# A graph network's message layer: radial matmuls of 384 columns in six groups of tiles, and GpSimd's waits at tiles 2 and 10

**Profiler page.** How to read it: one execution, slowest core, us unless ns; L and a number is a source line. 1 busy time by engine, 2 the same in 40 slices (tenths; PEclk the granted TensorE clock), 3 DMA queues, 4 the chain that set the end, 5 groups by cost and what they waited for, 6 DMA issues and landing times.

```text
span 4229.2 us, 53012 instructions
## 1 busy us (share of the span) xinstructions
PE 3513.2 (83%) x17205; PEld 2236.2 (53%) x17205; DVE 3333.5 (79%) x3822; ACT 695.0 (16%) x1038; POOL 3072.9 (73%) x3050
## 2 busy tenths in 40 slices
PE   2988888898889897359989889989898998998873
PEld 1444444444444454346666666666666666665653
DVE  7877776767676777568988888889888888888875
ACT  0111111111111111011211212212211211212110
POOL 2777777777777776777777777777777777777747
PEclk9999999999999998569999999999999999999985
DMA  2111111111111111112222222222222222222211
GB/s 72 38 31 38 31 38 30 38 30 38 29 40 28 40 28 32 24 41 55 49 56 53 50 55 47 56 55 49 55 55 47 56 55 47 56 55 47 55 30 25
DMA packets 169733, 185.29 MB, mean 44 GB/s; under 512 B 57906, under 2 KB 136805, under 8 KB 163175
## 3 DMA queue, kind: packets, MB, share of 16 engines
q1 hardware_dynamic: 72486, 134.98, 11.3%
q0 software_dynamic: 97216, 49.97, 7.1%
HBM read 122.11 MB, written 62.61 MB: 44 GB/s over the span
## 4 chain that ended last, share of the span: by engine, by line
PE 21%; POOL 16%; issue 12%; DMA 5%; DVE 3%; POOLq 0%; DVEq 0%; ACT 0%
POOL got L557 14%; PE ps_m L794 9%; PE ps_r L821 7%; DMA got<-x_d,idx 5%; PE ps_r L823 3%; POOL hid L533 2%; PE ps_m L811 2%; DVE part L1360 1%; DVE x_room L1339 1%; DVE unit L1339 0%; PE ps_m L803 0%; DMA hid<-run_d,pos 0%; DVE runs L1174 0%; DVE prod L1389 0%; POOLq L552 0%
## 5 line engine op out<-in xcount | busy, mean ns | idle before, releaser
L557 POOL DMA_INDIRECT got<-x_d,idx x1568 | 1656.8, 1057 | 577.4 <-issue 520.7
L821 PE MATMUL ps_r<-wc,hid 128*128 128x256 f32 x3136 | 945.7, 383 | 42.7 <-DVE prod L1389 29.0
L823 PEld LDWEIGHTS ps_r<-wc,hid 128*128 128x128 f32 x3136 | 598.3, 191 | 81.8
L823 PE MATMUL ps_r<-wc,hid 128*128 128x128 f32 x3136 | 604.4, 275 | 0.0
L821 PEld LDWEIGHTS ps_r<-wc,hid 128*128 128x128 f32 x3136 | 497.0, 193 | 178.6 <-issue 108.3
L794 PE MATMUL ps_m<-x_room,ident 128*128 128x512 f32 x768 | 427.5, 697 | 148.3 <-DVE x_room L1339 148.3
L1381 DVE TENSOR_TENSOR prod<-ps_r,f_along 128x1024 f32<-128x1024 f32 x392 | 478.6, 1221 | 86.1 <-PE ps_r L823 58.1
L748 PE MATMUL ps_r<-rest_f,hid 128*128 128x448 bf16 x1372 | 512.7, 374 | 0.2
L748 PE MATMUL ps_r<-inv_len,hid 128*128 128x448 bf16 x1372 | 510.9, 372 | 0.0
L748 PE MATMUL ps_r<-w_sb,hid 128*128 128x448 bf16 x1372 | 509.4, 371 | 0.0
L510 POOL DMA_INDIRECT got<-in_x_dram,idx_deep x364 | 355.8, 978 | 183.8 <-issue 107.0
(11 more groups left out here) (191 smaller groups left out, 4785.4 us busy)
## 6 DMA issues: line engine op xcount, KB each, us to landing
run_d<-runs_t SPq DMA_DIRECT2D x196, 256.0 KB, 2.1
hid<-weight_t SPq DMA_DIRECT2D x98, 512.0 KB
got<-x_d,idx POOLq DMA_INDIRECT x1568
frame_d<-x_sb SPq DMA_DIRECT2D x7, 1008.0 KB, 4.1
frame<-frame_d SPq DMA_DIRECT2D x98, 72.0 KB
frame_b<-frame_d SPq DMA_DIRECT2D x98, 72.0 KB, 1.8
got<-in_x_dram,idx_deep POOLq DMA_INDIRECT x364, 2.3
f_along<-in_x_dram,idx_deep POOLq DMA_INDIRECT x364, 2.3
```

The lines of the kernel that those rows point to most:

```text
L557: pool.indirect_dma_start(got[k][:, t, :], None, x1_d, bass.IndirectOffsetOnAxis(ap=idx[k][:, t:t + 1], axis=0)).then_inc(got2_landed[k], 16)
L821: pe.matmul(ps_r[:, g % 2, t // 2, 256 * (t % 2):256 * (t % 2) + 256], h, wc[:, 0:256], start=True, stop=True)
L823: mm = pe.matmul(ps_r[:, g % 2, 2, 128 * t:128 * t + 128], h, wc[:, 256:384], start=True, stop=True)
```

**Timings so far.**

- time, median of 3 runs: 4228.58 us (4218.22 to 4234.15)
- profiled execution: its own time / span of its trace: 4231.21 / 4229.2 us
- TensorE busy: 3513.2 us (83%)
- VectorE busy: 3333.5 us (79%)
- GpSimd busy: 3072.9 us (73%)
- ScalarE busy: 695.0 us (16%)
- 2200 to 2600 us, in the message layer: TensorE / VectorE / GpSimd busy: 359.96 / 343.13 / 298.80 us of 400
- granted TensorE clock in that stretch: 0.95

**Task.**

```python
src, dst = (edge_index[0], edge_index[1])
R = jax.nn.relu(abs_distances[:, None] @ w1 + b1) @ w2 + b2     # E x 384, the radial weights
Y = spherical_harmonics(rel_vec)
Fj = features[src]                                              # E x 32: 8 scalars, 8 vectors
for i, (mo, lo) in enumerate(RS):                               # RS = [(8, 0), (8, 1)]
    for j, (mi, li) in enumerate(RS):
        ...
        acc = acc + _NORM[i] * jnp.einsum('euv,ef,evi,ofi->euo', Rb[..., k], Yf, Fb, C)
out = out.at[dst].add(msg)
...
x = _layernorm(x + _L0_gnn_ref(x, src, dst), axis=-1)
x = _layernorm(x + _L1_gnn_ref(x, edge_weight, edge_attr_3, edge_index, ...), axis=-1)
```

**Patch.** The 16 tiles of a batch are taken in six groups of 3, 3, 3, 3, 2 and 2 tiles in place of four groups of 4. A tile has one matmul of 384 columns into a 512-column bank of its own, in place of one of 256 and one of 128. VectorE's products and halvings follow the groups. The eight planes of `add_halves` are spread over the gaps between groups as 3, 2, 2, 1 in place of 3, 3, 2. The scan of the batch two before stands after group 3 in place of group 2. GpSimd waits before tile 2 for all radial groups two batches back, and before tile 10 for groups 0 and 1 of the batch before.

```diff
-SG = 4
-GROUPS = T // SG
+SG = 3
+SIZES = (3, 3, 3, 3, 2, 2)
+GROUPS = len(SIZES)
+FIRST = [sum(SIZES[:g]) for g in range(GROUPS)]
...
-                        if rounds > 0 and t % SG == 0 and t > 0:
-                            pool.wait_ge(radial_ready, GROUPS * (b - 1) + t // SG)
+                        if rounds > 0 and t in (2, 10):
+                            pool.wait_ge(radial_ready, GROUPS * (b - 1) + 2 * (t // 10))
                             pool.sem_inc(pool_go, 1)
...
-                for t in range(SG):
-                    col = (g * SG + t) * P
-                    h = hid[k][:, col:col + P]
-                    pe.matmul(ps_r[:, g % 2, t // 2, 256 * (t % 2):256 * (t % 2) + 256], h,
-                              wc[:, 0:256], start=True, stop=True)
-                    mm = pe.matmul(ps_r[:, g % 2, 2, 128 * t:128 * t + 128], h, wc[:, 256:384],
-                                   start=True, stop=True)
+                for t in range(SIZES[g]):
+                    col = (FIRST[g] + t) * P
+                    mm = pe.matmul(ps_r[:, g % 2, t, 0:RD], hid[k][:, col:col + P], wc[:, :], start=True, stop=True)
...
-                        add_halves(b - 1, 1 - k, (3, 4, 5))
+                        add_halves(b - 1, 1 - k, (3, 4))
                     radial(b, k, 3)
                     if not isinstance(b, int) or b > 0:
-                        add_halves(b - 1, 1 - k, (6, 7))
+                        add_halves(b - 1, 1 - k, (5, 6))
+                    radial(b, k, 4)
+                    if not isinstance(b, int) or b > 0:
+                        add_halves(b - 1, 1 - k, (7,))
+                    radial(b, k, 5)
...
-                        dve.tensor_tensor(prod[q][:, :, 0:2, :, :],
-                                          ps_r[:, q, 0:2, :].rearrange("p n (t b v u) -> p (n t) b v u", t=2, b=2, u=MUL),
+                        dve.tensor_tensor(prod[q][:, 0:size, 0:2, :, :],
+                                          ps_r[:, q, 0:size, 0:256].rearrange("p t (b v u) -> p t b v u", b=2, u=MUL),
...
-                        if g == 2 and not first:
+                        if g == 3 and not first:
                             scan2(b - 2, k)
```

More of the change, by code:

```diff
@@ L188, in build_program @@
         wt_out = [sb(f"wt_out{k}", [P, P]) for k in range(2)]
-        prod = [sb(f"prod{k}", [P, SG, D // MUL, 2 * MUL, MUL]) for k in range(2)]
+        prod = [sb(f"prod{k}", [P, 4, D // MUL, 2 * MUL, MUL]) for k in range(2)]
         sq = prod[0][:, :, :, :, :].rearrange("p a b c d -> p (a b c d)")
@@ L799, in add_last_halves @@
             def add_last_halves(lo, hi):
-                pe.wait_ge(halves_ready, GROUPS * (BATCHES - 1) + hi // SG)
+                pe.wait_ge(halves_ready, GROUPS * (BATCHES - 1) + (FIRST + [T]).index(hi))
                 for v in range(MUL):
@@ L851, in _ @@
             pe.wait_ge(scanned, 2 * BATCHES - 2)
-            for lo, hi in ((0, 2 * SG), (2 * SG, 3 * SG), (3 * SG, T)):
+            for lo, hi in ((0, FIRST[3]), (FIRST[3], FIRST[5]), (FIRST[5], T)):
                 add_last_halves(lo, hi)
@@ L1338, in halve @@
                     dve.wait_ge(summed, b - 1)
-                dve.tensor_tensor(halves[k][:, :, SG * g:SG * (g + 1), :].rearrange("p v t (b u) -> p (t b) v u", u=MUL),
-                                  prod[q][:, :, :, 0:MUL, :].rearrange("p t b v u -> p (t b) v u"),
-                                  prod[q][:, :, :, MUL:2 * MUL, :].rearrange("p t b v u -> p (t b) v u"), ALU.add).then_inc(halves_ready, 1)
+                size = SIZES[g]
+                dve.tensor_tensor(halves[k][:, :, FIRST[g]:FIRST[g] + size, :].rearrange("p v t (b u) -> p (t b) v u", u=MUL),
+                                  prod[q][:, 0:size, :, 0:MUL, :].rearrange("p t b v u -> p (t b) v u"),
+                                  prod[q][:, 0:size, :, MUL:2 * MUL, :].rearrange("p t b v u -> p (t b) v u"), ALU.add).then_inc(halves_ready, 1)
             def scan2(b, k):
@@ L1375, in layer1 @@
                     for g in range(GROUPS):
-                        cut = slice(SG * g, SG * (g + 1))
+                        size = SIZES[g]
+                        cut = slice(FIRST[g], FIRST[g] + size)
                         q = g % 2
@@ L1388, in layer1 @@
                             dve.wait_ge(turned_copied, 2 * (b + 1))
-                        dve.tensor_tensor(prod[q][:, :, 2:4, :, :],
-                                          spread(ps_r[:, q, 2, :].rearrange("p (t v u) -> p t v u", t=SG, u=MUL), 2, 2),
+                        dve.tensor_tensor(prod[q][:, 0:size, 2:4, :, :],
+                                          spread(ps_r[:, q, 0:size, 256:RD].rearrange("p t (v u) -> p t v u", u=MUL), 2, 2),
                                           spread(f_across[k][:, cut, :, :, :].rearrange("p t c a v -> p t c (a v)"),
                                                  4, MUL), ALU.mult).then_inc(multiplied, 1)
-                        if g == 2 and not first:
+                        if g == 3 and not first:
                             scan2(b - 2, k)
```

**Outcome.** The edit saved 3.5% of the run time.

| | before | after |
|---|---|---|
| median of 8 runs each | 4227.76 us | 4078.34 us (4077.53 to 4081.08) |
| ratio | | 0.9647 (95% interval 0.9636 to 0.9657) |
| profiled execution: its own time / span | 4231.21 / 4229.2 us | 4078.85 / 4077.1 us |
| one batch of the message layer, mean of 2200 to 3800 us | 22.76 us | 21.21 us |
| granted TensorE clock, 2200 to 2600 us | 0.95 | 1.00 |

The kernel is 3.5% faster, some 150 us, about three times what was forecast. The batch is 1.55 us shorter (starts of `part` in the timeline), and 98 x 1.55 is 152 us: the whole gain lies in the message layer.

What follows compares the result with a forecast made beforehand. GpSimd was taken to set the message layer's pace, VectorE and TensorE close behind. From a gain of 0.45 to 0.9 us per batch, about 0.5 us was expected, 48 us in all: 4180 us, range 4125 to 4250 us.

Steps and rivals of the forecast that it cites:

- GpSimd's 21.7: Message layer: GpSimd's time for one batch, 21.7 us, with VectorE's batch growing from 19.9 to some 21.4 us, still under it.
- The term that the forecast did have: GpSimd in the message layer: shorter radial-group waits save 0.45 us per batch, up to 0.9 with long issue gaps; 45 to 90 us.
- The ring through tile 12: Message layer: landing, rotation, summing, radial group 2, gather, landing form a loop; cutting it gains 45 to 90 us over 98 batches.
- VectorE's cost: Message layer: six more products per batch cost 0.4 us, plus about 0.9 us waiting at groups 2 and 3; batch some 21.4 us.
- The matmul's shape: TensorE's radial work: 384-column matmuls move the same columns, 0.655 us a tile becoming at best 0.64, nearly nothing.
- The way to the other side: Message layer: landings stay, VectorE's waits of 1.0 us every second batch lengthen the period; about 4280 us, chance of slower 0.17.

**Why the prediction was wrong.**

The forecast was 4180 us with a range down to 4125; the kernel took 4078.34. The direction was right, the size was a third of the measured one, and the reason given was a minor one.

**Main cause.** GpSimd's gather loop held the pace of the message layer, and its gathers were long because VectorE's halvings (the additions of the two halves of each product, which read both operands from SBUF) hold up a gather that starts during one until it is nearly over: one that started with a halving of four tiles took 2.01 us in place of 0.94. The change took 82.0 us off the gathers' own time (1656.8 to 1574.8 us, 1568 gathers) and 69.4 us off the gaps before them (577.4 to 508.0 us), 151.4 us against 152.1 us of span.
**The step that failed** was to set VectorE's new batch of 21.4 us under "GpSimd's 21.7", as if that were a constant, and so to put the change in the gathers' own length at nothing. It was made of gathers of 0.94 us that had been stretched to a mean of 1.06 by the engine whose instructions the change cuts up; this missing term measured 82.0 us. The term that the forecast did have, 45 to 90 us for GpSimd's waits and long gaps, was sized well: the gaps fell by 69.4 us. The profile had the missing term: the same instruction with the same work took 0.94 to 2.03 us, and no long one was looked up beside VectorE.

**The ring through tile 12.** The forecast had GpSimd's wait for radial group 2 close a ring with the landing, and the new wait at tile 10 cut it, for 45 to 90 us. As a single edit it was sized well: the new waits alone gave 4188.98 against 4242.44 us, 1.3%, and 50.7 us of it lay in the gaps. But it does not carry the result. The changed kernel with its waits put back to tiles 4, 8 and 12 took 4086.35 us, ratio 0.9635, no different from the change as a whole (0.9647): with the small groups and the late scan the old waits hold up next to nothing (18.1 us in 1400 us, at most 1.1 us each).

**The gaps, and the place of the scan.** The other 69.4 us come from gaps in the gather loop. Before, from 2200 to 3800 us, they were 24 waits at tile 12 (38.5 us) and ten long gaps ahead of tile 1 (38.6 us, up to 5.2 us each) for which the profile shows no wait; after, 11 gaps ahead of tile 1 of about 2 us were left. Much of them goes back to a 512 KB load that SyncE issued beside a batch's last gather, which then landed 5.5 us after its issue. Moving that load alone behind the landing took 4143.75 us (0.9759) and cut the gaps by 68.9 us with all old waits in place. Cutting the wait at tile 12 with the load left where it was took off 50.7 us, so the two edits take much of the same gaps; that the late landing and the wait at tile 12 are two ends of one chain is argued from this, not tested. The changed kernel moves the load too, since it stands behind the scan's store in SyncE's queue and the scan comes one group later. The scan moved alone took 4130.6 us (0.9738) and cut the gaps by 69.2 us; the change without it took 4129.52 us (0.9728) and cut them by 55.4 us. The forecast did not speak of the scan. The gains are not additive: the waits, the load's place and the scan's place are worth 1.3, 2.4 and 2.6% alone, the whole 3.5%. Why a gap ahead of tile 1 comes every seventh batch or so, and why it is shorter once the load is away, no run shows.

**VectorE's cost** was forecast at 0.4 us of fixed cost and waits of 0.9 us at groups 2 and 3, for a batch of 21.4 us (19.9 and these two add up to 21.2, not 21.4; and its own figures, 3 x 0.65 + 1.7 - 2.6, give a wait of 1.05 us). Measured: 21.04 us where no landing is waited for, with one wait of 0.75 us at group 3 and none at group 2. The fixed cost of 0.07 us for each instruction comes out: starts lie 1.13, 0.87 and 0.60 us apart for four, three and two tiles. What this cost is worth in the kernel's time was not tested. In the changed kernel VectorE waits for landings only 6 times in 1400 us and GpSimd has short gaps, and a batch takes 21.21 us, so both now run at nearly one pace. Which of them sets it was not tested either.

**The slower clock** was left out of the sum. Before, VectorE's landing waits left TensorE idle for 4 us, and behind such a stall its first six sums took 4.35 us where they take 2.84 after; the mean granted clock of the layer was 0.95 of the upper level (2.4 GHz), with short stretches at the lower (1.2 GHz) behind such stalls, and 1.00 after. It went with the late landings: with the load moved away, or with the halving from PSUM, the clock was 0.99. What it cost by itself no run shows.

**The matmul's shape** was forecast to be worth nearly nothing, and was: with 256 and 128 columns again the changed kernel took 4093.91 us, ratio 0.9652.

**The way to the other side**, landings that stay where they are while VectorE pays for six more instructions, did not come up: landing waits fell from 136.7 to 9.6 us in the 1400 us looked at.

**What to carry to other kernels.**

When an engine that looks 73% busy issues the same instruction over and over, split its time over a batch into its instructions, the least gap between two, and what the gaps hold above that. If little is left above the least gaps, it is full in spite of its share, and every instruction of it that is longer than the shortest is to be laid beside what the other engines did at that moment; only an edit that shortens those instructions shows that they set the pace.

**What the hardware showed that was not expected.**

- An indirect gather that starts during a VectorE halving with both operands in SBUF takes what is left of that instruction, less 0.13 us, and then its own 0.94 us (165 of 166 gathers of the kernel before, within 0.03 us; 2.03 us at the most). During products with one operand in PSUM, of the same 1.2 us, it stays at 0.94 to 0.96 us. A halving that starts during a gather is not held up (1.22 us with and without).
- A gather issued 0.3 us behind a 512 KB load of SyncE's queue landed after 5.5 us. In the same kernel one issued with no load beside it (tile 15, at 2915.69 us) had landed after 2.4 us.
- Splitting a halving in two recovers a part of the hold-up (35.7 us of 153.3 us that go when the operand leaves SBUF): each hold-up is shorter, but 292 gathers meet a halving in place of 166.
